# An audio tower with routed experts: another order ahead of the batches, fewer VectorE operations per batch, and one listed order of all stages

**Profile.** One profiled execution on the slowest core, in us unless ns is written; L12 is line 12 of the kernel. 1 busy time (PEld: TensorE's weight loads), 2 busy tenths in 40 slices (PEclk: granted clock), 3 DMA queues, 4 the chain that ended last, 5 costly groups with the idle time before them and its releaser, 6 DMA issues.

```text
span 411.5 us, 10989 instructions
## 1 busy us (share of the span) xinstructions
PE 334.1 (81%) x3465; PEld 278.7 (68%) x3465; DVE 281.7 (68%) x892; ACT 206.8 (50%) x582; POOL 201.3 (49%) x217
## 2 busy tenths in 40 slices
PE   0756998898879988630589999999999999999980
PEld 0354776576756856430259999999987888888970
DVE  5637456989898887659538878787856566556650
ACT  1243439465866854320057988887833333433420
POOL 7997500264835624648577777100027455730131
PEclk9965559559696585555599999999999999999996
DMA  6600000604321101102434454322234444543300
GB/s 175 215 0 1 3 1 2 205 23 122 99 61 30 32 19 35 41 21 50 136 105 138 134 163 138 125 79 106 80 140 167 158 161 153 172 149 127 134 21 12
DMA packets 26226, 38.41 MB, mean 93 GB/s; under 512 B 6934, under 2 KB 11910, under 8 KB 26172
## 3 DMA queue, kind: packets, MB, share of 16 engines
q1 hardware_dynamic: 19324, 27.90, 19.8%
q0 software_dynamic: 6848, 9.81, 9.0%
HBM read 11.57 MB, written 6.41 MB: 44 GB/s over the span
## 4 chain that ended last, share of the span: by engine, by line
PE 58%; DVE 22%; ACT 9%; issue 5%; DMA 1%; DVEq 1%; SPq 1%; POOLq 0%; ACTq 0%
PE ps_qk L1427 3%; PE ps_tok L1427 3%; DVE wg_sb L1134 3%; PE ps_qk L1428 3%; PE ps_tok L1428 3%; PE ps_sim L1447 3%; PE ps_qk L1429 3%; PE ps_sim L1446 3%; PE ps_sim L1448 3%; PE ps_norm L1447 3%; PE ps_tok L1429 3%; PE ps_norm L1446 3%; PE ps_norm L1448 3%; PE ps_tok L1327 2%; ACT wqkv_sb L796 2%
## 5 line engine op out<-in xcount | busy, mean ns | idle before, releaser
L588 POOL DMA_INDIRECT out<-row x47 | 46.2, 984 | 97.5 <-DVE row L1164 56.7
L554 POOL DMA_INDIRECT rows<-row,pos x48 | 64.2, 1338 | 49.3 <-DVE pos L1030 32.3
L796 ACT ACTIVATE wqkv_sb<-ps_tok 128x512 f16<-128x512 f32 x60 | 35.5, 597 | 44.4 <-PE ps_tok L1429 43.7
L796 ACT ACTIVATE wqkv_sb<-ps_qk 128x512 f16<-128x512 f32 x61 | 36.3, 597 | 34.3 <-PE ps_qk L1429 32.8
L565 POOL DMA_INDIRECT row<-rows,gidx x47 | 44.6, 948 | 17.1 <-issue 13.9
L1134 DVE SCALAR_TENSOR_TENSOR wg_sb<-ps_tok,wqkv_sb 128x512 f16<-128x512 f32 x60 | 39.3, 688 | 17.4 <-ACT wqkv_sb L796 9.6
L1134 DVE SCALAR_TENSOR_TENSOR wg_sb<-ps_qk,wqkv_sb 128x512 f16<-128x512 f32 x61 | 40.1, 688 | 12.5 <-PE ps_sim L1448 5.5
L1446 PE MATMUL ps_norm<-w2h,wqkv_sb 128*128 x244 | 44.4, 219 | 0.7 <-DVE wg_sb L1134 0.7
L1448 PE MATMUL ps_norm<-w2h,wg_sb 128*128 x244 | 44.4, 219 | 0.0
L1447 PE MATMUL ps_norm<-w2l,wqkv_sb 128*128 x244 | 44.4, 219 | 0.0
L1448 PE MATMUL ps_sim<-w2h,wg_sb 128*128 x240 | 43.8, 219 | 0.0
(11 more groups left out here) (284 smaller groups left out, 944.6 us busy)
## 6 DMA issues: line engine op xcount, KB each, us to landing
wraw<-w1s SPq DMA_DIRECT2D x75, 256.0 KB
wraw<-in_L_ffn_W SPq DMA_DIRECT2D x4, 512.0 KB, 7.8
w1row<-in_L_ffn_W SPq DMA_DIRECT2D x4, 512.0 KB, 8.7
wraw<-in_L_ffn_W SPq DMA_DIRECT2D x8, 256.0 KB, 4.6
wqkv_sb<-in_L_attn_w_qkv SPq DMA_DIRECT2D x1, 768.0 KB, 4.6
rows<-row,pos POOLq DMA_INDIRECT x48, 3.4
row<-rows,gidx POOLq DMA_INDIRECT x47
out<-row POOLq DMA_INDIRECT x47
```

The source lines that it names most:

```text
L554: pool.indirect_dma_start(rows, bass.IndirectOffsetOnAxis(ap=pos[:, b, j:j + 1], axis=0), row[0:TOK, NT * b + j, :], None).then_inc(sent, 16)
L588: pool.indirect_dma_start(out_rows, bass.IndirectOffsetOnAxis(ap=row[0:n, t, DEST:DEST + 1].bitcast(U32), axis=0), row[0:n, t, 0:D], None, ...
L796: act.activation(hhi[:, u % 3, at], HPS[u % 2][:, at], ACT.Relu).then_inc(h_high, 1)
```

**Starting point.**

| what | value |
|---|---|
| median of three runs (lowest, highest) | 415.13 us (410.87, 415.55) |
| profiled execution | 413.32 us |
| its span | 411.5 us |
| TensorE (PE) busy | 334.1 us, 81% |
| VectorE (DVE) busy | 281.7 us, 68% |
| ScalarE (ACT) busy | 206.8 us, 50% |
| GpSimd (POOL) busy | 201.3 us, 49% |
| mean granted TensorE clock | 0.822 |
| first product after the tables (L1453), ahead of the expert units | 201.44 us after the start |

**Computes.**

```python
# x: (8, 32, 750); D = 128, H = 8 heads of 64, E = 8 experts with F = 512, top K = 2
xt = transpose(x, (0, 2, 1))
x_emb = einsum('btc,dc->btd', diff_in_time(xt), W_ve) + b_ve
x_smooth = (ewma(x_emb) + flip(ewma(flip(x_emb)))) * 0.5        # decay 0.9, both directions
h = einsum('btd,ed->bte', x_smooth, W_lin) + b_lin              # 8 x 750 tokens of 128

xn = l2norm(layernorm(h)) * D ** 0.5 * gamma                    # attention over channels
q, k, v = heads(xn @ w_qkv)                                     # (b, head, 64, n)
q, k = l2norm(q) * exp(temperature), l2norm(k)
attn = softmax(einsum('bhdn,bhen->bhde', q, k) * 8)
h = h + einsum('bhde,bhen->bhdn', attn, v) @ w_out

xf = layernorm(h)                                               # experts
vals, idx = top_k(softmax(xf @ Wr + br), 2)
h = h + sum_e share_e * (relu(xf @ W1[e] + b1[e]) @ W2[e] + b2[e])
```

**Patch.**

- The inputs are loaded in another order, and the sums of the two scans are made on VectorE and brought to SR by DMAs instead of by additions on GpSimd. The scans of the second group stand in the list of stages (smooth_a, smooth_b).
- gamma goes into a small matrix (aTg) on ScalarE instead of into a scaled copy of w_qkv on VectorE. The products of the output weights (rest) come after the first batch's projection (qk). TensorE runs 16 products of 512 columns, whose results are not used, in between the setup's own.
- The counts of each batch are made by products on TensorE (RUNNING) and copied to SBUF by VectorE. The squares in the refinement of the inverse roots are made on ScalarE. The pair's code is (a + 64)(b + 64) instead of 16ab + a + b.
- norm2 waits for copy_c as well. The chunks of w2 are split before those of w1.
- One listed order of all stages and batches replaces the lags.

```diff
...
-CHUNKS = [(k, n) for k in ("w1", "w2") for n in range(E * F // WCH)] + [("b2", 0)]
-
-W1_CHUNKS = E * F // WCH
+CHUNKS = [(k, n) for k in ("w2", "w1") for n in range(E * F // WCH)] + [("b2", 0)]
+W1_FIRST = E * F // WCH
...
-STAGES = [
-    ("tokens", 0), ("rank", 4), ("copy_s", 0), ("qk", 1), ("shares", 4),
-    ("exps", 2), ("place", 4), ("var", 0), ("copy_k", 1), ("tokens2", 3), ("prods", 1), ("rho", 0), ("rest", 0),
-    ("kappa", 0), ("square", 3), ("copy_c", 3), ("var2", 3), ("probs", 2), ("sim", 1), ("norms", 1), ("rho2", 3),
-    ("gram", 0), ("clamp", 1), ("norm2", 3), ("shift_w", 1), ("high_w", 3), ("copy_gram", 0), ("union", 2),
-    ("gram_rest", 0), ("qk_split", 0), ("low_w", 3), ("turn", 0), ("top2", 3), ("roots", 1), ("gram_mid", 0), ("copy_u", 2),
-    ("gram_low", 0), ("px", 2), ("scatter", 4), ("scores", 1), ("copy_px", 2), ("copy_turn", 0),
-    ("exp_logits", 3),
-]
-SCHEDULE = [(name, s - lag) for s in range(B + max(lag for _, lag in STAGES))
-            for name, lag in STAGES if 0 <= s - lag < B]
+ORDER = """
+smooth_a.0 tokens.0 copy_s.0 var.0 rho.0 kappa.0 gram.0 qk_high.0 shift_w.0 turn.0 qk_split.0 copy_gram.0
+high_w.0 gram_rest.0 gram_mid.0 smooth_b.0 tokens.1 copy_s.1 gram_low.0 qk.0 copy_turn.0 var.1 rho.1 kappa.1
+gram.1 copy_k.0 copy_gram.1 sim.0 gram_rest.1 low_w.0 rest.0 tokens.2 prods.0 copy_s.2 var.2 gram_mid.1
+gram_low.1 norms.0 qk.1 clamp.0 rho.2 roots.0 copy_k.1 kappa.2 gram.2 turn.1 prods.1 norms.1 high_w.1
...
+SCHEDULE = [(step.split(".")[0], int(step.split(".")[1])) for step in ORDER.split()]
+STAGES = list(dict.fromkeys(name for name, _ in SCHEDULE))
...
+        RUNNING = ps_small[0:1, 416:416 + NP]
...
-            for g in range(2):
+            def load_x(g):
                 sp.dma_start(x_sb[:, g, :], x[GB * g:GB * (g + 1)].rearrange("b c t -> (b c) t")).then_inc(load[f"x{g}"], 16)
+
             sp.dma_start(wlin_sb[:, :], w_lin).then_inc(load["wlin"], 16)
             sp.dma_start(wve_sb[:, :], w_ve).then_inc(load["wve"], 16)
             sp.dma_start(vext[:, C:KA], b_ve.rearrange("(d a) -> d a", a=1)).then_inc(load["bve"], 16)
+            load_x(0)
             sp.dma_start(blin_sb[:, :], b_lin.rearrange("(d a) -> d a", a=1)).then_inc(load["blin"], 16)
-            sp.dma_start(wr_sb[:, :], w_r).then_inc(load["wr"], 16)
             sp.dma_start(gamma_sb[:, :], gamma.rearrange("(d a) -> d a", a=1)).then_inc(load["gamma"], 16)
             sp.dma_start(wqkv_sb[:, :], w_qkv).then_inc(load["wqkv"], 16)
+            sp.dma_start(wr_sb[:, :], w_r).then_inc(load["wr"], 16)
+            load_x(1)
+            sp.dma_start(wout_sb[:, :, :], w_out.rearrange("(p r) n -> r p n", r=128)).then_inc(load["wout"], 16)
             sp.dma_start(temp_sb[:, :], temperature.rearrange("h a b -> (a b) h").to_broadcast((128, H))).then_inc(load["temp"], 16)
-            sp.dma_start(wout_sb[:, :, :], w_out.rearrange("(p r) n -> r p n", r=128)).then_inc(load["wout"], 16)
             sp.dma_start(br_sb[:, :], b_r.rearrange("(a e) -> a e", a=1).to_broadcast((128, E))).then_inc(load["br"], 16)
 
+            def smooth_rows(g):
+
+                sp.wait_ge(smooth_sum, g + 1)
+                for i in range(GB):
+                    if GB * g + i:
+                        sp.dma_start(SR[0:C, GB * g + i, :], lr[C * i:C * i + C, g, :]).then_inc(smooth_in[GB * g + i], 16)
+
+            smooth_rows(0)
...
+            step(pool, pool.memset(ones[:, :], 1.0))
+            pool.memset(ones16[:, :], 1.0).then_inc(ones_ready, 1)
+            pool.affine_select(out=ident[:, :], in_=ones[:, :], compare_op=ALU.is_equal, fill=0.0,
+                               base=0, pattern=[[-1, 128]], channel_multiplier=1).then_inc(ident_ready, 1)
             const(pool.memset(decay[:, :], DECAY))
+            const(pool.memset(SR[32:64, 0, :], 1.0))
...
-            for b in range(B):
-                g, i = b // GB, b % GB
-                step(pool, pool.memset(SR[32:64, b, :], 1.0))
-                pool.wait_ge(scans, 2 * g + 2)
-                pool.tensor_tensor(SR[0:C, b, :], lr[C * i:C * i + C, g, :], rl[C * i:C * i + C, g, :],
-                                   ALU.add).then_inc(smooth, 1)
-                pool.wait_ge(smooth, b + 1)
...
+                    act.wait_ge(consts, 4)
+                step(act, root(kap[:, 3, :], kap[:, 2, :], UP_TOKEN))
+                act.activation(kap[:, 1, :], kap[:, 3, :], ACT.Square).then_inc(done["rho"], 1)
 
             def rho2_(b):
                 act.wait_ge(done["var2"], b + 1)
-                root(rho2[:, 2, :], rho2[:, 1, :], 0).then_inc(done["rho2"], 1)
+                step(act, root(rho2[:, 2, :], rho2[:, 1, :], 0))
+                act.activation(rho2[:, 0, :], rho2[:, 2, :], ACT.Square).then_inc(done["rho2"], 1)
...
+            def scan_right(g):
+
                 dve.wait_ge(load[f"x{g}"], 16)
                 step(dve, dve.tensor_tensor(diff[:, g, 1:T], x_sb[:, g, 1:T], x_sb[:, g, 0:T - 1], ALU.subtract))
                 step(dve, dve.tensor_scalar(rl0[:, g:g + 1], diff[:, g, T - 1:T], 10.0, None, ALU.mult))
-                dve.wait_ge(consts, 9)
+                dve.wait_ge(consts, 1)
                 dve.tensor_tensor_scan(lr[:, g, :], decay[:, :].to_broadcast((128, T)), diff[:, g, :], 0.0, ALU.mult,
                                        ALU.add).then_inc(scans, 1)
+
+            def scan_left(g):
+
                 dve.tensor_tensor_scan(rl[:, g, ::-1], decay[:, :].to_broadcast((128, T)), diff[:, g, ::-1], rl0[:, g:g + 1],
                                        ALU.mult, ALU.add).then_inc(scans, 1)
+                dve.wait_ge(scans, 2 * g + 2)
                 if g == 0:
-                    dve.wait_ge(load["wve"], 16)
-                    dve.wait_ge(load["bve"], 16)
-                    dve.tensor_scalar(vext[:, 0:C], wve_sb[:, :], 0.05, None, ALU.mult).then_inc(setup_dve, 1)
-                    dve.wait_ge(consts, 13)
-                    dve.tensor_scalar(cmat[:, 0:D], ident[:, :], 1.0 / D, None, ALU.subtract).then_inc(setup_dve, 1)
-                    dve.tensor_scalar(cmat[:, D:D + 1], ones[:, 0:1], 1.0 / D, None, ALU.mult).then_inc(setup_dve, 1)
-                    dve.tensor_copy(ik[:, 0:KA], ident[0:KA, 0:KA]).then_inc(setup_dve, 1)
-                    dve.wait_ge(load["gamma"], 16)
-                    dve.wait_ge(load["wqkv"], 16)
-                    dve.tensor_scalar(wg_sb[:, :], wqkv_sb[:, :], gamma_sb[:, :], None, ALU.mult).then_inc(setup_dve, 1)
-                    dve.wait_ge(load["blin"], 16)
-                    dve.wait_ge(setup_sb, 2)
-                    dve.tensor_tensor(wc1T[:, C:KA], wc1T[:, C:KA], blin_sb[:, :], ALU.add).then_inc(setup_dve, 1)
+                    dve.tensor_tensor(SR[0:C, 0, :], lr[0:C, 0, :], rl[0:C, 0, :], ALU.add).then_inc(smooth_in[0], 16)
+                    dve.wait_ge(smooth_in[0], 16)
+                dve.tensor_tensor(lr[:, g, :], lr[:, g, :], rl[:, g, :], ALU.add).then_inc(smooth_sum, 1)
+
+            for g in range(2):
+                step(dve, dve.memset(diff[:, g, 0:1], 0.0))
+            dve.wait_ge(ident_ready, 1)
+            dve.tensor_scalar(cmat[:, 0:D], ident[:, :], 1.0 / D, None, ALU.subtract).then_inc(setup_dve, 1)
+            dve.tensor_scalar(cmat[:, D:D + 1], ones[:, 0:1], 1.0 / D, None, ALU.mult).then_inc(setup_dve, 1)
+            dve.tensor_copy(ik[:, 0:KA], ident[0:KA, 0:KA]).then_inc(setup_dve, 1)
+            dve.wait_ge(load["wve"], 16)
+            dve.wait_ge(load["bve"], 16)
+            dve.tensor_scalar(vext[:, 0:C], wve_sb[:, :], 0.05, None, ALU.mult).then_inc(setup_dve, 1)
+            scan_right(0)
+            dve.wait_ge(load["blin"], 16)
+            dve.wait_ge(setup_sb, 2)
+            dve.tensor_tensor(wc1T[:, C:KA], wc1T[:, C:KA], blin_sb[:, :], ALU.add).then_inc(wc1_ready, 1)
+            scan_left(0)
...
-                step(dve, dve.tensor_tensor(t, y, y, ALU.mult))
...
+                dve.wait_ge(done["copy_c"], b + 1)
...
-                step(dve, dve.tensor_copy(ids[:, :, :], topi[:, :, 0:2]))
-                dve.scalar_tensor_tensor(code[:, 0, :], ids[:, :, 0], 16.0, ids[:, :, 1], ALU.mult, ALU.mult)
-                step(dve, dve.tensor_tensor(code[:, 1, :], ids[:, :, 0], ids[:, :, 1], ALU.add))
-                step(dve, dve.tensor_tensor(code[:, 0, :], code[:, 0, :], code[:, 1, :], ALU.add))
-                dve.tensor_tensor(mask[:, b % 2], code[:, 0, :].rearrange("p (j k) -> p j k", k=1).to_broadcast((TOK, NT, NP)),
+                step(dve, dve.tensor_scalar(ids[:, :, :], topi[:, :, 0:2], CODE, None, ALU.add))
+                step(dve, dve.tensor_tensor(code[:, :], ids[:, :, 0], ids[:, :, 1], ALU.mult))
...
-                dve.wait_ge(done["top2"], b + 1)
-                dve.tensor_reduce(mrow[:, :], mask[:, b % 2].rearrange("p j e -> p e j"), AX, ALU.add)
                 dve.wait_ge(chosen_ready, b + 1)
                 dve.tensor_tensor(chosen[:, b % 2], chosen[:, b % 2], exl[:, b % 2], ALU.mult)
```

(127 more changed lines are left out.)

145 lines of the change are left out of this document (76 added, 69 removed).

**After the run.** Run time went down by 3.5%.

| kernel | median | lowest to highest | ratio to the kernel before, 95% interval |
|---|---|---|---|
| before | 413.0 us | 409.56 to 415.55 | |
| changed | 400.26 us | 395.8 to 403.17 | 0.9645 (0.9575 to 0.9716) |

The change makes the kernel 12.7 us faster. The kernel before has a fourth run here, 409.56 us, which moves its median from 415.13 to 413.0 us. The profiled execution of the changed kernel is its fastest, 395.8 us with a span of 394.1, so what its trace shows is some 4 us better than its median, and the two profiled executions lie 17.5 us apart and not 12.7.

What follows compares the result with a forecast made beforehand. It took a chain across all engines to bound the work ahead of the batches, and VectorE and TensorE jointly the batches. 8 + 5 + 3 = 16 us off 415.13 gave 399, rounded down to 398, range 387 to 408.

Steps and rivals of the forecast that it cites:

- The early start: Ahead of the batches: first tokens near 12 us, first projection near 29 instead of 37.16, counted as 8 us saved.
- The relief of VectorE: In the batches: VectorE loses 1.3 us net per batch, 10 us in eight batches, half of it counted as time saved.
- The price on TensorE: In the batches: six more narrow products at 0.247 us each and one carry, about 1.6 us more TensorE work per batch.
- The listed order: At the start and in the tail, where neither engine is full: batches overlap more freely, counted as 3 us saved.
- The way to a slower kernel: TensorE takes all 13 us, in-order engines stall, no earlier start survives: near 424 us; slower by over 2% had chance 0.04.

**Why the prediction came near the time, and which of its terms were wrong.**

The time, 400.26 us, lies within the range of 387 to 408 and 2 us from the 398 that were predicted. The main cause of the 12.7 us is two parts together, the new work ahead of the batches (the new front) and the listed order of the stages. The new front alone gives 5.2 us (413.0 to 407.8), and the listed order on top of it 8.7 (407.8 to 399.1). The other way round, the listed order together with the operations taken off VectorE (the lean operations), on the old front, gives 4.9 us (413.0 to 408.2), and the new front on top of that 7.9 (408.2 to 400.3). So each brings about 5 us by itself and more with the other; the listed order with neither the front nor the lean operations was not run. The third part, the lean operations, gives nothing: with them put back the kernel took 399.1 us, with them 400.3. A higher clock is not the cause: from the second to the last projection it was 0.70 before and 0.71 after.

The prediction counted 8 us for the front, 3 for the order and 5 for the lean operations, 16 in all, where the steps measured 5.2, 8.7 and none. That its time came near is partly luck: two terms were too large and one far too small, and the kernel before, taken at 415.13 us, has a median of 413.0 with its fourth run. It forecast a gain of 17 us, and 12.7 was measured.

- **The early start: right in kind, too large in size.** The prediction had the first tokens near 12 us and the first projection near 29, and counted 8 us. They came at 10.92 and 24.87, earlier still. But with the new front alone, in the old order, the first projection was 13.6 us earlier (23.59 for 37.16), the second only 7.9 (41.51 for 49.39) and the last 7.2 (140.25 for 147.49), and the kernel 5.2. Part of the work was only moved: the products of the output weights now stand behind the first projection (from 30.23 to 34.54 us in the changed kernel's chain). The second projection would have been the better mark. The prediction read the 2.69 us of the long subtraction and did not ask why it was so long: in the changed kernel the same operation takes 1.22 us, with no additions on GpSimd beside it.
- **The relief of VectorE: the step that failed.** The prediction took TensorE and VectorE for joint limits and counted half of VectorE's 10 us as time. VectorE did lose the 10: it is busy for 273.1 us, and for 283.5 with the lean operations alone put back. The half is what failed, as none of it showed in the time. From the second to the last projection TensorE is busy for 93% of the time (83.75 of 89.76 us) at a granted clock of 0.71, VectorE for 83%, and the counts, some 6 us of work, went to the fuller engine. In the old order of the stages this even costs: with new front and old order the kernel took 407.8 us with the old operations and 416.1 with the lean ones, 8.2 us more by the medians and 6.4 by the ratios to the kernel before (0.9851 and 1.0006); with only the counts given back to VectorE it took 409.2. A part of that cost goes with a lower clock (0.65 for 0.71 from the second to the last projection), which no run explains; behind the last projection the clock was 0.50 in both, and the lean kernel took 4.0 us longer there.
- **The price on TensorE: about twice what it was, and wrong in its terms.** It was put at 1.6 us per batch, 13 in all; by the groups of the trace it is about 6 (2.4 for the narrow products, 6.5 for the two carries, less 2.7 for the product that they replace). Six narrow products were taken at 0.247 us each; all six took 0.31 us, since such products overlap: the 0.247 is the mean length of one instruction, and the 35 of that group together took 3.7 us, 0.11 each. Only one carry was counted, as one more such product (six and one at 0.247 us are 1.7 us and not 1.6). There are two, both float32: that of 28 columns took 0.18 us, and that of 168 columns 0.85 us at the low clock, where the bfloat16 product that it replaces took 0.33. In the tail, where batches follow one another in one chain, the rank stage grew from 1.49 to 2.64 us.
- By the Trainium skill, page "FP8 and Floating Point Precision", section "TensorE Precision Notes", true float32 takes four passes through the array. The trace shows two instructions for each of these products and 2.6 times the time of the bfloat16 product with as many columns (0.85 for 0.33 us), so the direction agrees and the factor here is smaller.
- **The listed order: right in sign, far too small.** It was given 3 us for the start and the tail. The tail did not get shorter (39.3 us from the last projection to the tables before, 40.9 after); the gain is in the middle. With the new front and the old operations the second projection came 1.5 us earlier in the listed order, the stretch from there to the last one took 93.8 us for 98.7, and the tail 41.8 for 41.9. The early split of the expert weights is needed for it: with the split moved back behind the second layer norm, in the listed order, the kernel took 406.8 us instead of 399.1, and TensorE waited 8.4 us for the attention weights where it had waited 2.6. Other waits got shorter, and the clock in this stretch was 0.61 for 0.68, so how the 7.6 us came about is shown in part only. The split put about into its listed places in the old order gave 409.8 us, no gain over 407.8; there its first pair came at 37.9 us and not at 29.7. Which of the other stages' places are needed with it, and how exact the split's own has to be, was not separated and stays open.
- **The way to a slower kernel** was the added products on TensorE, a listed order that makes the in-order engines stall, and an early start that is lost. The first showed without the second, at 416.1 us, where front and operations were changed and the order was not; there the first projection stayed early (23.68 us) and the gain was used up behind it. The listed order did not stall: it was worth 8.7 us. The 424 us named for this way are not the sum of its terms, as 415 and 13 are 428.

**What to carry to other kernels.**

Before moving work from one nearly full engine to another, take both engines' busy time over the stretch in question: here VectorE at 82% gave work to TensorE at 90%, and nothing was gained. Judge an earlier start by the second or third batch, not by the first, since work that was only put off comes in between. Filler work such as the split of weights is worth moving early only if its inputs are there: with the split two steps earlier and the chunks of w1 first, ScalarE waited 10.6 us for their bias rows, every stage behind it in the queue waited too, and the kernel took 413.0 us for 407.8. And do not price a product by the mean length of one instruction where many overlap; take the busy time of the group.

**What the runs showed of the hardware.**

**The recorded clock has to be held against durations.** A clock of 1.00 is 2.4 GHz, and 0.50 is 1.2 GHz. The six products of a projection took 2.74 us in the kernel before at 49.39 us, where the record has 0.50, and 1.47 at 63.10, where it has 1.00. In the kernel with the old front, the listed order and the lean operations the record has 1.00 without a break from the start to 65 us, and the same six products took 2.74 us twice in that time and 1.46 at 63.31:

```profile
35.65 2.74 PE L1288 MATMUL ps_qk<-qk_parts,g_sb 97*33 97x512 bf16 x6
46.86 2.74 PE L1288 MATMUL ps_qk<-qk_parts,g_sb 97*33 97x512 bf16 x6
```

```profile
46.86:49.60 2.74, 2.74 (x12) 1.11 (x11) 1.03 (x4) 1.35 (x3) 0.00 (x0) 1.00 0.02 4
```

By their durations they ran at the low level. So the record is wrong there, and this execution's mean of 0.88, against 0.83 in that of the changed kernel, is too high and no reason for a difference in time.

**A busy TensorE can stay at the low level.** In the changed kernel, from 20 to 40 us:

```profile
20.00:40.00 20.00, 17.48 (x91) 13.54 (x90) 11.36 (x25) 9.38 (x29) 2.89 (x16) 0.50 0.27 73
```

The projection in this stretch took 2.74 us, which agrees with the 0.50. The Trainium skill, page "TensorE: Matmul & The Clock Gate", section "What's actually happening", says that "the default state is throttled, and activity releases the throttle". With TensorE busy for 17.48 of 20 us no release shows in this stretch.

**An operation on VectorE took twice as long beside additions on GpSimd.** The long subtraction of the weight split (33x1024, float32) took 2.68 us in the kernel before, and 2.69 us with the old front and the listed order, each time while GpSimd added the rows of a batch:

```profile
31.38 2.08 POOL L491 TENSOR_TENSOR SR<-big 32x750 f32<-32x750 f32 x1
31.86 2.68 DVE L854 TENSOR_TENSOR prod<-qk_w,qk_parts 33x1024 f32<-33x1024 f32 x1
```

```profile
26.10 2.11 POOL L515 TENSOR_TENSOR SR<-big 32x750 f32<-32x750 f32 x1
26.61 2.69 DVE L880 TENSOR_TENSOR prod<-qk_w,qk_parts 33x1024 f32<-33x1024 f32 x1
```

With the new front, where GpSimd makes only small constants at that time, it took 1.22 us in the changed kernel and 1.21 in that with the old order and operations. No run moved the additions alone. The difference, 1.5 us, is a part of the 12.3 us by which the first projection came earlier.
